# Softmax row sums taken by ScalarE, four row tiles in an accumulator bank, and two small jobs moved from VectorE to GpSimd

## The edit

probs has ScalarE's exponential write the row sum as well (accum_out). The weighing matmuls leave out the column of ones and put four row tiles of 128 columns in a bank; a new step, scale, takes the reciprocals of four sums at once, and mixed handles four row tiles. GpSimd makes h less n, and in the norm also the shift, which VectorE made before. The planner's cost table follows (h_less_n 1.6 on GpSimd, probs 1.17 for 1.05, weigh 0.893 for 0.9), the ranks of the graphs, the lead of the setup and the surcharge on VectorE have other values, and some waits for setup steps are added. The diff, cut to its core:

```diff
+        row_sum = [sb(f"row_sum{k}", [P, T]) for k in SLOTS] * PAIRS
...
-        HEAD_START = (1057, 263, 391, 115, 172, 157, 85, 75)
-        SETUP_LEAD = 1304.0
-        DVE_PRICE = 0.36
+        HEAD_START = (770, 784, 101, 87, -141, -127, -299, -313)
+        SETUP_LEAD = 857.0
+        DVE_PRICE = 0.28
...
-            return bank_of(k, L, "acc", t // 2)[:, t % 2 * VW:(t % 2 + 1) * VW]
+            return tile_of(bank_of(k, L, "acc", t // TH), t % TH)
...
-                if t % 2 == 0 and h == 0:
-                    take(k, L, "acc", t // 2)
+                if t % TH == 0 and h == 0:
+                    take(k, L, "acc", t // TH)
                 pe.wait_ge(*made("keep", k, L, t, h))
                 for i in range(h * TH, (h + 1) * TH):
-                    m = pe.matmul(acc(k, L, t), tile_of(turned_of(k, L, t), i), vals[k][:, i, 0:VW], start=t % 2 == 0 and i == 0, stop=i == T - 1, skip_group_check=True)
+                    m = pe.matmul(acc(k, L, t), tile_of(turned_of(k, L, t), i), vals[k][:, i, 0:D], start=t % TH == 0 and i == 0, stop=i == T - 1, skip_group_check=True)
                 m.then_inc(*signal("weigh", k, L, t, h))
-                if h == H - 1 and t == GROUPS[t // 2][-1]:
-                    read_by(k, L, "acc", t // 2, last=("mixed", k, L, t // 2))
+                if h == H - 1 and t % TH == TH - 1:
+                    read_by(k, L, "acc", t // TH, last=("mixed", k, L, t // TH))
...
-                act.activation(p, p, ACT.Exp, bias=shift_by[k][:, t:t + 1]).then_inc(*signal("probs", k, L, t))
+                act.activation(p, p, ACT.Exp, bias=shift_by[k][:, t:t + 1], accum_out=row_sum[k][:, t:t + 1]).then_inc(*signal("probs", k, L, t))
...
-                for g in groups_of(h):
-                    act.wait_ge(*made("mixed", k, L, g))
+                act.wait_ge(*made("mixed", k, L, h))
...
-            def do_shift(k, L, h):
-                dve.wait_ge(*made("rstd", k, L, h))
-                dve.scalar_tensor_tensor(tiles_of(shift[k], h), mean_var[k][:, h * TH:(h + 1) * TH, 0], -1.0, tiles_of(rstd[k], h),
-                                         ALU.mult, ALU.mult).then_inc(*signal("shift", k, L, h))
...
-                dve.tensor_copy(s1_col[k][:], vals[k][:, :, D]).then_inc(*dve_s.done("s1_col", k, L))
-                dve.wait_ge(*dve_s.last())
+                m = dve.tensor_copy(s1_col[k][:], vals[k][:, :, D])
                 if L == "att2":
-                    dve.tensor_scalar(s1_minus[k][:], s1_col[k][:], -1.0, None, ALU.mult).then_inc(*dve_s.done("s1_minus", k, L))
-                dve.memset(vals[k][:, :, D:VW], 1.0).then_inc(*signal("s1", k, L))
+                    m.then_inc(*dve_s.done("s1_col", k, L))
+                    dve.wait_ge(*dve_s.last())
+                    m = dve.tensor_scalar(s1_minus[k][:], s1_col[k][:], -1.0, None, ALU.mult)
+                m.then_inc(*signal("s1", k, L))
...
-            def mixed(k, L, g):
-                r = GROUPS[g]
-                n = len(r)
-                sums = bank_of(k, L, "acc", g)[:, 0:n * VW].rearrange("p (t w) -> p t w", w=VW)
-                dve.wait_ge(*made("weigh", k, L, r[-1], H - 1))
-                dve.reciprocal(rsum[k][:, r[0]:r[-1] + 1], sums[:, :, D]).then_inc(*dve_s.done("rsum", k, L, g))
-                dve.wait_ge(*dve_s.last())
+            def scale(k, L, h):
+                dve.wait_ge(*made("probs", k, L, h * TH + TH - 1))
+                dve.reciprocal(tiles_of(rsum[k], h), tiles_of(row_sum[k], h)).then_inc(*signal("scale", k, L, h))
+
+            def mixed(k, L, h):
+                sums = bank_of(k, L, "acc", h)
+                dve.wait_ge(*made("weigh", k, L, h * TH + TH - 1, H - 1))
+                dve.wait_ge(*made("scale", k, L, h))
                 if L == "att0":
-                    for h in sorted({t // TH for t in r}):
-                        dve.wait_ge(*made("own_out", k, h))
-                    for t in r:
+                    dve.wait_ge(*made("own_out", k, h))
+                    for t in range(h * TH, (h + 1) * TH):
                         dst = tile_of(extra[k], t)
-                        m = dve.scalar_tensor_tensor(dst, acc(k, L, t)[:, 0:D], rsum[k][:, t:t + 1], dst, ALU.mult, ALU.add)
+                        m = dve.scalar_tensor_tensor(dst, acc(k, L, t), rsum[k][:, t:t + 1], dst, ALU.mult, ALU.add)
                 else:
-                    m = dve.tensor_tensor(extra[k][:, r[0] * P:(r[-1] + 1) * P].rearrange("p (t d) -> p t d", d=D), sums[:, :, 0:D],
-                                          rsum[k][:, r[0]:r[-1] + 1].rearrange("p (t o) -> p t o", o=1).broadcast_to([P, n, D]), ALU.mult)
-                m.then_inc(*signal("mixed", k, L, g))
+                    m = dve.tensor_tensor(half_of(extra[k], h).rearrange("p (t d) -> p t d", d=D), sums.rearrange("p (t d) -> p t d", d=D),
+                                          tiles_of(rsum[k], h).rearrange("p (t o) -> p t o", o=1).broadcast_to([P, TH, D]), ALU.mult)
+                m.then_inc(*signal("mixed", k, L, h))
...
-            def h_less_n(k, l, h):
-                dve.wait_ge(*made("n", k, l, h))
-                dve.tensor_tensor(half_of(gru_r[k], h), half_of(extra[k], h), half_of(gru_hn[k], h), ALU.subtract).then_inc(*signal("h_less_n", k, l, h))
...
-                r = tiles_of(rstd[k], h)
+                r, b = tiles_of(rstd[k], h), tiles_of(shift[k], h)
                 pool.wait_ge(*made("mean_var", k, L, h))
                 pool.tensor_scalar(r, mean_var[k][:, h * TH:(h + 1) * TH, 1], EPS, 1.0, ALU.add, ALU.mult).then_inc(*pool_s.done("var", k, L, h))
+                pool.tensor_scalar(b, mean_var[k][:, h * TH:(h + 1) * TH, 0], -1.0, 1.0, ALU.mult, ALU.mult).then_inc(*pool_s.done("minus_mean", k, L, h))
+                pool.wait_ge(*pool_s.at("var", k, L, h))
+                pool.tensor_tensor(r, r, tiles_of(minus_half, h), ALU.pow).then_inc(*pool_s.done("root", k, L, h))
                 pool.wait_ge(*pool_s.last())
-                pool.tensor_tensor(r, r, tiles_of(minus_half, h), ALU.pow).then_inc(*signal("rstd", k, L, h))
+                pool.tensor_tensor(b, b, r, ALU.mult).then_inc(*signal("rstd", k, L, h))
...
+            def h_less_n(k, l, h):
+                pool.wait_ge(*made("n", k, l, h))
+                pool.tensor_tensor(half_of(gru_r[k], h), half_of(extra[k], h), half_of(gru_hn[k], h), ALU.subtract).then_inc(*signal("h_less_n", k, l, h))
```

More of the change, by code:

```diff
@@ L207, in build @@
             "mask": {"DVE": 0.62, "POOL": 3.7}, "edges": {"DVE": 0.62, "POOL": 3.7},
-            "stats": {"DVE": 0.8}, "mean_var": {"DVE": 0.33}, "rstd": {"POOL": 1.4}, "shift": {"DVE": 0.2},
+            "stats": {"DVE": 0.8}, "mean_var": {"DVE": 0.33}, "rstd": {"POOL": 1.95},
             "h_nat": {"ACT": 0.8, "DVE": 0.6}, "turn": {"PE": 0.38}, "hT": {"ACT": 0.5, "DVE": 0.6},
             "hT_split": {"DVE": 1.15}, "nat_split": {"DVE": 1.06}, "q": {"PE": 0.7}, "q_hi": {"ACT": 0.59}, "q_lo": {"DVE": 0.67},
-            "vals": {"PE": 0.45}, "vals_out": {"ACT": 0.36, "DVE": 0.34}, "s1": {"DVE": 0.42}, "own": {"PE": 0.9}, "own_out": {"ACT": 0.52, "DVE": 0.6},
-            "s2": {"PE": 0.65}, "logits": {"PE": 1.48}, "best": {"DVE": 1.18}, "less": {"DVE": 0.22}, "leaky": {"ACT": 1.32}, "probs": {"ACT": 1.05},
-            "pturn": {"PE": 0.37}, "keep": {"ACT": 0.5, "DVE": 0.61}, "weigh": {"PE": 0.9}, "mixed": {"DVE": 0.6},
+            "vals": {"PE": 0.45}, "vals_out": {"ACT": 0.36, "DVE": 0.34}, "s1": {"DVE": 0.22}, "own": {"PE": 0.9}, "own_out": {"ACT": 0.52, "DVE": 0.6},
+            "s2": {"PE": 0.65}, "logits": {"PE": 1.48}, "best": {"DVE": 1.18}, "less": {"DVE": 0.22}, "leaky": {"ACT": 1.32}, "probs": {"ACT": 1.17},
+            "pturn": {"PE": 0.37}, "keep": {"ACT": 0.5, "DVE": 0.61}, "weigh": {"PE": 0.893}, "scale": {"DVE": 0.2}, "mixed": {"DVE": 0.62},
             "elu": {"ACT": 0.54}, "x": {"DVE": 1.4},
@@ L216, in build @@
             "gate": {"PE": 1.4}, "gate_out": {"ACT": 0.64}, "r_n": {"DVE": 0.65}, "n_sum": {"DVE": 0.61}, "n": {"ACT": 0.68},
-            "h_less_n": {"DVE": 0.61}, "z_part": {"DVE": 0.7}, "state": {"DVE": 0.66}, "state_hi": {"ACT": 0.65, "DVE": 0.45},
+            "h_less_n": {"POOL": 1.6}, "z_part": {"DVE": 0.7}, "state": {"DVE": 0.66}, "state_hi": {"ACT": 0.65, "DVE": 0.45},
             "state_lo": {"DVE": 0.61, "POOL": 1.6}, "back": {"PE": 0.35}, "nat_hi": {"ACT": 0.5, "DVE": 0.6}, "nat_lo": {"DVE": 0.6},
@@ L253, in list_steps @@
                     step("rstd", k, L, h, after=[("mean_var", k, L, h)])
-                    step("shift", k, L, h, after=[("rstd", k, L, h)])
                     for t in range(h * TH, (h + 1) * TH, 2):
-                        step("h_nat", k, L, t, after=[("shift", k, L, h)] + ([before("store", kp, h)] if L == "att0" else []))
+                        step("h_nat", k, L, t, after=[("rstd", k, L, h)] + ([before("store", kp, h)] if L == "att0" else []))
                 for h in range(H):
@@ L276, in list_attention_steps @@
```

(33 more changed lines are left out.)

## What the kernel has to compute

```python
# att0: bilinear attention      GNN: three GRU steps         att2, att3: additive attention
logits = h@W@a_1 + (h@W@a_2).T + h@W@a_12@(h@W).T            # 1024 x 1024 (att0)
attention = softmax(where(adj > 0, leaky_relu(logits), -9e15), axis=-1)
out = elu(h @ W_1 + (attention @ h) @ W_2)
...
aggr = A.T @ (h @ weight[i]); r, z = sigmoid(...), sigmoid(...)
n = tanh(i_n + r * h_n); h = (1 - z) * n + z * h             # three times
...
out = elu(softmax(where(adj > 0, e, lowest)) @ (h @ W))      # att2, att3
```

## Baseline

| | |
|---|---|
| median of 3 runs | 1197.33 us (1194.2 to 1197.95) |
| profiled execution, its own time | 1195.69 us |
| its span in the profile | 1193.9 us |
| busy: TensorE, VectorE, ScalarE, GpSimd | 95%, 78%, 69%, 41% of the span |
| chain that ended last | PE 66%, DVE 10%, ACT 6%, issue 5%, POOL 4% |
| GpSimd, one mask tile / one edges tile | 3714 ns x55 / 3697 ns x53 |
| VectorE, reciprocals of row sums, 128x2 | 15.7 us, 96 of 164 ns |
| VectorE, mixed 128x256 (att2, att3) / 128x128 (att0) | 27.2 us, 64 of 425 ns / 19.5 us, 64 of 347 ns |
| VectorE, ones into the values | 1.6 us, 24 of 65 ns |
| VectorE, read of its accumulator after best | 15.8 us, 192 of 82 ns |
| ScalarE, exponential of a score tile | 218.8 us, 192 of 1144 ns |

### Profiler output for the unedited kernel

One profiled execution on the slowest core, in us unless ns is written; L12 is line 12 of the kernel. 1 busy time (PEld: TensorE's weight loads), 2 busy tenths in 40 slices (PEclk: granted clock), 3 DMA queues, 4 the chain that ended last, 5 costly groups with the idle time before them and its releaser, 6 DMA issues.

```text
span 1193.9 us, 22874 instructions
## 1 busy us (share of the span) xinstructions
PE 1136.0 (95%) x8000; PEld 1018.5 (85%) x8000; DVE 926.7 (78%) x2248; ACT 829.2 (69%) x1312; POOL 494.1 (41%) x252
## 2 busy tenths in 40 slices
PE   7999999999999999989999999999999999999997
PEld 6787898889878988978898888789988998878987
DVE  5976697877668989866687776779998676668886
ACT  1766586676457987856676675567997874457897
POOL 5840014980010499991105960011599990001000
PEclk9999999999999999999999999999999999999999
DMA  9100300100312001000300101230011000000001
GB/s 304 52 1 1 142 1 1 36 1 2 141 49 94 2 19 54 1 2 1 142 1 1 37 1 40 103 139 4 1 37 36 1 2 1 1 1 1 1 2 36
DMA packets 30222, 44.53 MB, mean 37 GB/s; under 512 B 3360, under 2 KB 21920, under 8 KB 30112
## 3 DMA queue, kind: packets, MB, share of 16 engines
q1 hardware_dynamic: 27696, 42.48, 10.0%
q10 hardware_dynamic: 2416, 0.59, 0.2%
HBM read 38.87 MB, written 4.19 MB: 36 GB/s over the span
## 4 chain that ended last, share of the span: by engine, by line
PE 66%; DVE 10%; ACT 6%; issue 5%; POOL 4%; DVEq 0%; ACTq 0%; POOLq 0%
PE psum L678 21%; PE psum L695 13%; PE psum L551 9%; PE psum L556 7%; PE psum L558 6%; PE psum L557 6%; PE psum L628 3%; DVE scores L982 3%; POOL mask L1109 2%; ACT scores L790 2%; POOL edges L1114 2%; ACT scores L797 1%; ACT turned L803 1%; DVE stats L907 1%; DVE turned L996 1%
## 5 line engine op out<-in xcount | busy, mean ns | idle before, releaser
L678 PE MATMUL psum<-vals,turned 128*128 128x129 f32 x3072 | 422.7, 283 | 17.0 <-DVE turned L996 7.5
L678 PEld LDWEIGHTS psum<-vals,turned 128*128 128x128 f32 x3072 | 372.5, 192 | 24.6 <-DVE turned L996 9.2
L982 DVE CUSTOM_DVE_ANT_0 scores<-psum,mask 128x1024 f32<-128x1024 f32 x192 | 233.5, 1217 | 33.5 <-PE psum L551 19.9
L1101 POOL TENSOR_SCALAR rstd<-mean_var 128x4 f32<-128x4 f32 x64 | 14.1, 221 | 515.3 <-DVE mean_var L913 495.5
L797 ACT ACTIVATE scores<-scores,shift_by 128x1024 f32<-128x1024 f32 x192 | 218.8, 1144 | 6.2 <-DVE shift_by L989 4.9
L1109 POOL TENSOR_SCALAR mask<-adj_in 128x1024 bf16<-128x1024 int32 x55 | 204.2, 3714 | 39.2 <-DVE scores L982 35.1
L1114 POOL TENSOR_SCALAR edges<-adj_in 128x1024 fp32r<-128x1024 int32 x53 | 194.9, 3697 | 2.0 <-DVE mask L894 1.5
L551 PE MATMUL psum<-ident_r,scores_r 128*128 128x128 f32 x1536 | 187.5, 253 | 7.5 <-ACT scores L797 6.1
L803 ACT ACTIVATE turned<-psum 128x512 f32<-128x512 f32 x270 | 155.2, 590 | 48.1 <-PE psum L551 46.6
L551 PEld LDWEIGHTS psum<-ident_r,scores_r 128*128 128x128 f32 x1536 | 155.4, 140 | 17.3 <-ACT scores L797 7.4
L790 ACT ACTIVATE scores<-scores,s_col 128x1025 f32<-128x1025 f32 x128 | 146.6, 1145 | 32.8 <-DVE scores L982 28.6
(11 more groups left out here) (142 smaller groups left out, 1956.0 us busy)
## 6 DMA issues: line engine op xcount, KB each, us to landing
adj_in<-in_adj SPq DMA_DIRECT2D x32, 1024.0 KB, 9.0
xs<-in_x SPq DMA_DIRECT2D x16, 256.0 KB, 3.2
out_x<-h_nat SPq DMA_DIRECT2D x16, 256.0 KB, 2.4
raw_w_hh<-in_L_gnn_w_hh SPq DMA_DIRECT2D x1, 192.0 KB, 7.8
raw_w_ih<-in_L_gnn_w_ih ACTq DMA_DIRECT2D x1, 192.0 KB, 8.0
raw_weight<-in_L_gnn_weight SPq DMA_DIRECT2D x1, 192.0 KB, 7.9
raw_W<-in_L_gnn_W ACTq DMA_DIRECT2D x2, 64.0 KB, 6.0
w_vals<-in_L_gnn_W ACTq DMA_DIRECT2D x2, 64.0 KB, 9.1
```

Of the source, the lines that this page charges most:

```text
L678: m = pe.matmul(acc(k, L, t), tile_of(turned_of(k, L, t), i), vals[k][:, i, 0:VW], start=t % 2 == 0 and i == 0, stop=i == T - 1, skip_grou ...
L982: dve.tensor_tensor_reduce(scores_of(k, L, t), logit.rearrange("p b n -> p (b n)"), mask[k][:, t, :], 1.0, LOWEST, ALU.add, ALU.max, top_o ...
```

## On the chip

New time over old: 1.027, so slower.

The changed kernel takes 1228.6 us (1227.24 to 1229.85, 4 runs) against 1196.55 us of the kernel before on the same chip: a ratio of 1.027, 95% interval 1.0247 to 1.0292. It is 32 us slower. The profiled execution took 1229.56 us, its span is 1227.8 us.

A forecast was written before the change was run, and what follows sets the result against it. TensorE was taken to bound the kernel, busy 1136 of 1194 us. Narrower matmuls 3, waits and fillers 8 and bank handovers 1 sum to 12 us saved from 1197: 1185 us, range 1168 to 1201.

The forecast's parts named there:

- That TensorE bounds the kernel and that its idle time and fillers are what can be won: TensorE is busy 1136 of 1194 us; its work, 58 us idle time and 28.9 us of fillers can be won.
- The narrower weighing matmul is worth 3 us: Weighing matmuls on TensorE stream 128 columns in place of 129; of 422.7 us that saves about 3 us.
- the term of 1 us for that: Four tiles in an accumulator bank halve its handovers, worth about 1 us.
- VectorE sheds 70 of 927 us: VectorE loses h less n (33.3 us), the norm's shift (17.3), half the reciprocals (8), ones (1.6), mixed operations' fixed part (10).
- ScalarE's row sums cost 16 us, at VectorE's price of 82 ns: 192 row sums on ScalarE, which is 69% busy, add 16 us if each costs VectorE's accumulator read, 82 ns.
- GpSimd takes 48 subtractions of some 1.3 us, 62 us in all: GpSimd gets 48 subtractions (h less n) at some 1.3 us each, 62 us beside its 494 us.
- The planner turns the freed time into a third of the waits for turned tiles and fewer fillers, 8 us: TensorE loses a third of its 7.5 and 6.6 us waits, about as much from other waits and fillers: 8 us.
- The named way to slower, the subtraction waiting in GpSimd's queue behind mask tiles, 1209 us: h less n queues behind 3.7 us mask or edge tiles; 24 of 48 hold TensorE 0.5 us; slower overall 0.17.

## Afterwards

### Why the prediction was wrong

The prediction was 1185 us, within 1168 to 1201, with 0.67 for faster. The kernel took 1228.6 us against 1196.55 us, 32 us slower.

**The main cause** is the order of work that the planner made with the new ranks of the graphs. It brings both graphs of a pair to the end of a GRU layer at the same time, twice in each pair. There the vector work of four half graphs comes in a row: in 8 us around the first such end VectorE is busy for 8.00 us and TensorE for 4.44, where the kernel before, which makes the states of two graphs at least 6 us apart, had TensorE busy for at least 7.94 of 8.00. At these ends TensorE's clock falls to 1.2 GHz, for 6.8 us at seven of the eight places, under dense matmuls. Three measurements carry this. TensorE's wait for the GRU state rose from 0.9 to 23.7 us and its granted clock fell from 0.995 to 0.975; idle time grew by 25.4 us, work by 25.3 us, and fillers shrank by 16.8 us, which makes the 33.9 us of the span. The new ranks put into the kernel before (its surcharge on VectorE kept, with the change's lead and waits for setup steps) took 1237.5 us against 1198.21 us: 39 us slower with no work moved, about 11 us of it in the wait for the state. And 144 filler matmuls put only into the gaps of the changed kernel brought the clock to 0.994 and the time to 1219.7 us, so the clock by itself is worth 9 us net of the fillers' own cost, about 20 us of TensorE's work.

**A second part of the loss** is the start, some 8 us as an estimate. The new ranks let the second graph of the first pair begin, while the kernel still loads the first graph's features first. VectorE's first instruction therefore waited for its features until 18.3 us (before 4.4), the copy of a setup product stood behind it, and TensorE waited 8.6 us for that (before 0.4). Every run with the new ranks has this wait, of 8.4 to 10.0 us, and every run with the old ones 0.4 us. No run changes it alone, so its share of the 32 us is read from the wait and not measured.

**Step by step.**

- *That TensorE bounds the kernel and that its idle time and fillers are what can be won*: right as far as it goes. It left out the third way in which TensorE's time changes, its clock. The profile before showed 0.995, so nothing could be won there, but the sum had no term for what could be lost: 25 us. Nor had it one for the start.
- *The narrower weighing matmul is worth 3 us*: its busy time fell from 422.7 to 417.0 us. The sign is right, the term is small either way. TensorE's wait of 1.1 us for the step that divides the sums is gone with four tiles in a bank, as the term of 1 us for that had it.
- *VectorE sheds 70 of 927 us*: failed. It was busy for 924.9 us. The named operations became 66 us less, but z_part, VectorE's product with the gate z in a GRU step, took 1279 ns instead of 683 (28.8 us more), since GpSimd now works beside it, and 20 more copies of turned tiles went to VectorE (12.8 us more), with other steps that two engines can do.
- *ScalarE's row sums cost 16 us, at VectorE's price of 82 ns*: mis-sized. ScalarE's accumulator read took 191 ns, 36.6 us in all. ScalarE's busy time did not grow (829.2 to 822.6 us), as it lost those copies (13.4 us) and others.
- *GpSimd takes 48 subtractions of some 1.3 us, 62 us in all*: right for these, at 1.37 us each and 64.5 us in all. But GpSimd's busy time rose by 117 us: the norm's shift takes 27 us there, which the prediction put at nothing, and 17 more subtractions for the low part of the state came to it, 28.5 us.
- *The planner turns the freed time into a third of the waits for turned tiles and fewer fillers, 8 us*: this step failed, and it decided the outcome. The waits for turned tiles fell only from 14.1 to 12.8 us. (A third of 14.1 us and as much again is 9 us, where the prediction put 8.) The fillers did become fewer, by 16.8 us, but idle time and the lower clock took more than that. The new ranks were treated as a detail, though they fix the order of every instruction. The planner's own reckoning of its order ends at 1183 us for the kernel before and at 1172 us for the changed one: it saw the gain of 11 us that was predicted. It has no term for a slower clock or for two engines that slow each other, and it supposes the second graph's features to be loaded first. In the diff, nearly equal ranks of the first two graphs (770 and 784 in place of 1057 and 263) were a sign to look at, though not a proof: the kernel before has such ranks in its last two pairs.
- *The named way to slower, the subtraction waiting in GpSimd's queue behind mask tiles, 1209 us*: the wrong mechanism. No subtraction followed directly on a mask or edge tile, and GpSimd stood idle for 271 us ahead of them; they stood behind each other, four in 5.5 us at an end of a layer. Moving the subtraction back to VectorE in the new order made the kernel slower still, 1240.5 us, because VectorE is the full engine there.

**What the moved work is worth** depends on the order. In the new ranks it is a small gain: 1228.6 us against 1237.5 us without it (the surcharge on VectorE differs between the two as well). In the old order it is a loss: the subtraction alone on GpSimd took 1215.3 us against 1196.1 us, all moved work together 1258.7 us. With the old planner values and the order planned anew it took 1243.8 us, and 1255.6 us without that plan's fillers. So the new ranks alone cost 39 us and the moved work alone 46 us, each in an order that the planner itself reckons to be poor (1208 and 1223 us, against 1183 us before). The gaps, the clock and the late start are what made this kernel slow; it is not shown that undoing the ranks would mend it, nor that the moved work would be faster than the kernel before in any order: no order that was tried is.

The trace shows VectorE and GpSimd in each other's way: two z_part operations took 3.45 us beside two subtractions of GpSimd that took 3.34 us, while they need 0.68 us each with GpSimd quiet. The Trainium skill, "SBUF — State Buffer", section "SBUF: two separate sides", says that a VectorE operation with two inputs from SBUF and a GpSimd operation that reads SBUF hold a port pair exclusively, for the whole instruction. The trace agrees: z_part has two such inputs, and on its own it never took over 0.70 us in the kernel before.

On the clock, the Trainium skill, "TensorE: Matmul & The Clock Gate", section "HAM oscillation — how this bites in real kernels", reckons the penalty of a halved clock as half of the time spent in it. The traces agree: the mean clock of 0.975 over 1227.8 us makes 30.7 us lost, and 6.0 us before, a difference of 24.7 us, and TensorE's work grew by 25.3 us.

### What to carry to other kernels

In a kernel whose planner or list scheduler fixes the order, a change of its priorities can be the largest part of a diff, whatever else the diff moves: read from the order which phases of the two interleaved streams will coincide, and ask whether TensorE has anything to do there. Check as well that loads issued by hand at the start are those that the new order needs first. Price a gap of TensorE twice, its length and the half clock behind it, and fill it with filler matmuls only where it is idle: 144 fillers in the gaps gained 9 us, 480 fillers, ten at every such step, lost about 6 (at the edge of the intervals: ratios of 1.029 to 1.0334 against 1.0247 to 1.0292). A step moved between engines under an order tuned for its old place can lose time though it relieves a busier engine (19 us lost, with 33 us of VectorE's work taken away), so judge such a move in more than one order: the order made anew from the old ranks was slow too, at 1243.8 us.

### What the runs showed of the hardware that was not expected

- Gaps of 1.0, 0.65 and 1.85 us, with short matmuls between them, and of 1.0, 0.65 and 1.2 us, came with 6.8 us at half clock seven times in the changed kernel, and with 3.4 us once. At the three places with 1.2 us the clock had fallen before the third gap: the 128x512 matmul at 213.84 us took 0.77 us, the one of the same step at 173.68 us, 0.47 us. In the kernel before TensorE waited only 0.9 us for the state, and its clock fell three times ahead of its end, for 3.4 us each.
- ScalarE's exponential with an accumulated output leaves a second record of 191 ns behind it (192 of them, 36.6 us), where VectorE's read of its accumulator takes 82 ns. The exponential itself stays at 1144 ns.
- The record of a VectorE operation that meets GpSimd grows to as much as 1.8 us (z_part: 675 to 1794 ns in the changed kernel), so such a collision shows as busy time and not as a wait.
